# Negative-edge masks of a signed graph-attention layer, made for two chunks in one VectorE instruction, with six mask buffers

**Profile.** One profiled execution on the slowest core, in us unless ns is written; L12 is line 12 of the kernel. 1 busy time (PEld: TensorE's weight loads), 2 busy tenths in 40 slices (PEclk: granted clock), 3 DMA queues, 4 the chain that ended last, 5 costly groups with the idle time before them and its releaser, 6 DMA issues.

```text
span 1332.6 us, 10848 instructions
## 1 busy us (share of the span) xinstructions
PE 1151.7 (86%) x3144; PEld 484.4 (36%) x3144; DVE 1137.5 (85%) x1372; ACT 1089.7 (82%) x1692; POOL 84.7 (6%) x81
## 2 busy tenths in 40 slices
PE   5989999999880888897987889889889888989996
PEld 4323333333230333343433333334344333434443
DVE  3278889887947999999999999999999999997573
ACT  4478998988846999899889889989888988996660
POOL 0000110000300000000200010001000100000010
PEclk9989999999895999999999999989899999999998
DMA  8987889888784344444434334434534534333210
GB/s 307 301 311 282 289 306 315 299 288 291 254 275 161 110 158 150 141 157 152 158 135 158 127 134 181 151 134 149 181 104 158 190 111 150 129 126 117 102 48 16
DMA packets 76850, 243.42 MB, mean 183 GB/s; under 512 B 12608, under 2 KB 22208, under 8 KB 71280
## 3 DMA queue, kind: packets, MB, share of 16 engines
q1 hardware_dynamic: 76784, 242.67, 51.9%
HBM read 238.25 MB, written 4.39 MB: 182 GB/s over the span
## 4 chain that ended last, share of the span: by engine, by line
PE 30%; ACT 25%; DVE 24%; issue 16%; DMA 3%; SPq 1%; DVEq 0%; POOL 0%; POOLq 0%; ACTq 0%
ACT weights L589 14%; PE ps_all L675 12%; PE ps_all L758 10%; ACT logits L569 9%; DVE products L1037 9%; DVE logits L933 8%; DVE holes L918 3%; PE ps_all L690 2%; DMA row_sb<-in_adj 2%; PE ps_all L705 2%; DMA chunks<-in_adj_t 1%; ACT masks L527 1%; ACT shift L567 1%; PE ps_all L707 1%; PE ps_all L782 1%
## 5 line engine op out<-in xcount | busy, mean ns | idle before, releaser
L758 PE MATMUL ps_all<-products,x_sb 128*128 128x512 f32 x1536 | 703.5, 610 | 138.0 <-DVE products L1037 137.5
L589 ACT ACTIVATE weights<-neg_max_bc,e_col 128x512 f32<-128x512 f32 x768 | 488.0, 707 | 29.0 <-DVE products L1037 29.0
L1037 DVE TENSOR_TENSOR products<-weights,chunks 128x1536 f32<-128x1536 f32 x256 | 447.4, 1765 | 50.8 <-PE ps_all L758 32.6
L758 PEld LDWEIGHTS ps_all<-products,x_sb 128*128 128x128 f32 x1536 | 288.8, 193 | 543.5 <-issue 363.3
L569 ACT ACTIVATE logits<-logits,shift 128x2048 f32<-128x2048 f32 (+3 forms) x204 | 358.7, 1758 | 6.6
L933 DVE CUSTOM_DVE_ANT_0 logits<-holes,neg_e_bc,neg_max 128x2048 f32<-128x2048 bf16 (+3 forms) x159 | 318.0, 2005 | 1.9
L675 PE MATMUL ps_all<-chunks,x_sb 128*128 128x512 f32 x512 | 254.6, 624 | 0.9 <-DMA chunks<-in_adj_t 0.9
L527 ACT ACTIVATE masks<-chunks 128x1024 bf16<-128x1024 f32 x128 | 131.0, 1044 | 41.7 <-DMA chunks<-in_adj_t 31.8
L933 DVE CUSTOM_DVE_ANT_0 logits<-holes,neg_e_bc 128x512 f32<-128x512 bf16 (+3 forms) x96 | 140.5, 1480 | 7.8 <-DMA neg_e_bc<-neg_e 6.8
L675 PEld LDWEIGHTS ps_all<-chunks,x_sb 128*128 128x128 f32 x512 | 90.7, 193 | 104.9 <-issue 103.4
L503 POOL TENSOR_TENSOR chunks<-chunks,keep_sb 128x128 f32<-128x128 f32 x68 | 66.7, 1003 | 748.7 <-DMA chunks<-in_adj_t 748.7
(11 more groups left out here) (102 smaller groups left out, 441.1 us busy)
## 6 DMA issues: line engine op xcount, KB each, us to landing
chunks<-in_adj_t SPq DMA_DIRECT2D x272, 512.0 KB, 4.0
row_sb<-in_adj SPq DMA_DIRECT2D x43, 1024.0 KB, 5.8
row_sb<-in_adj SPq DMA_DIRECT2D x15, 768.0 KB, 5.0
neg_e_bc<-neg_e SPq DMA_DIRECT2D x8, 768.0 KB, 8.6
row_sb<-in_adj SPq DMA_DIRECT2D x12, 512.0 KB, 5.0
neg_max_bc<-stats SPq DMA_DIRECT2D x8, 768.0 KB, 6.1
scale_bc<-stats SPq DMA_DIRECT2D x8, 768.0 KB, 5.0
row_sb<-in_adj SPq DMA_DIRECT2D x15, 256.0 KB, 5.4
```

The lines of the kernel that those rows point to most:

```text
L589: return nc.scalar.activation(weight, neg_max_bc[:, g % 2, k, :], ACT.Sigmoid, bias=e_col[:, column:column + 1])
L758: last = nc.tensor.matmul(ps_u[g % 2][k], x_sb[:, s, :], products[:, c % SETS, k, :], start=(s == 0), stop=(s == TILES - 1))
L1037: nc.vector.tensor_tensor(own, weights[:, c % SETS, :, :], slot.unsqueeze(1).broadcast_to([P, HEADS, W]), ALU.mult)\
```

**Timings so far.**

- time, median of 3 runs: 1335.51 us (1333.12 to 1336.61)
- the profiled execution's own time: 1334.46 us, its span 1332.6 us
- PE / DVE / ACT busy: 1151.7 / 1137.5 / 1089.7 us (86 / 85 / 82% of the span)
- DMA: 243.42 MB, mean 183 GB/s
- mask instruction on VectorE (L859): 128 times, 443 ns on average, 55.6 us
- mean granted TensorE clock: 0.965

**Reference program.**

```python
def _gat_head(h, node_adj, edge_adj, W, a):
    hW = h @ W
    hp = (node_adj > 0).astype(hW.dtype) @ hW
    hm = (node_adj < 0).astype(hW.dtype) @ hW
    e_plus = leaky_relu(concatenate([hp, hm], axis=1) @ a, ALPHA)[:, 0]
    e_minus = leaky_relu(concatenate([hm, hp], axis=1) @ a, ALPHA)[:, 0]
    att = where(edge_adj > 0, e_plus[None, :], NEG_INF)
    att = where(edge_adj < 0, e_minus[None, :], att)
    att = softmax(att, axis=1)
    return att * edge_adj @ hW
# adj without its diagonal is node_adj_norm and edge_adj_norm
node_support = node_adj_norm @ h
edge_output = _gru_cell(node_support, h, edge_Wih, edge_Whh, edge_bih, edge_bhh)
edge_support = (sum of _gat_head over the three heads) / HEADS
node_output = _gru_cell(edge_support, h, node_Wih, node_Whh, node_bih, node_bhh)
y = de[:, None] * edge_output + dn[:, None] * node_output
out = _layernorm(x + y)
```

**Modification.** One VectorE instruction now compares the signs of two chunks, 2n and 2n+1, with zero. It is issued in the odd slot, after the signs of both are there, and raises `masks_ready` by two. The even slots have no mask instruction on VectorE. There are six mask buffers instead of four, which ScalarE may fill as `chunk_done` allows (`chunk_done` of n - 5 instead of n - 3), and the unused region `gap` is gone. The ring of chunks stays at six.

```diff
-RING, MASKS, SETS = 6, 4, 3
+RING, MASKS, SETS = 6, 6, 3
...
-
-GAP = 896
...
-            sb1("gap", [P, GAP])
...
-                def lower_mask(n):
+                def lower_masks(n):
+
+                    pair = slice((n - 1) % MASKS, (n - 1) % MASKS + 2)
                     dve.wait_ge(signs_ready, n + 1)
-                    nc.vector.tensor_scalar(masks[:, n % MASKS, 1, :, :], masks[:, n % MASKS, 0, :, :], 0.0, None, ALU.is_lt)\
-                      .then_inc(masks_ready, 1)
+                    nc.vector.tensor_scalar(masks[:, pair, 1, :, :], masks[:, pair, 0, :, :], 0.0, None, ALU.is_lt)\
+                      .then_inc(masks_ready, 2)
...
-                    if slot < A_SLOTS:
-                        lower_mask(slot)
+                    if slot < A_SLOTS and slot % 2 == 1:
+                        lower_masks(slot)
```

**Estimate beforehand.** TensorE was taken to bound phase one from 100 to 300 us. Saving of 3 us and added lateness of 1 us summed to -2 us, inside the spread of the runs: 1333.5 us, range 1325 to 1342.

**After the run.** Slower: a run takes 1.3% more time than it did.

The change made the kernel slower: 1354.73 us median of 6 runs (1349.46 to 1355.38), against 1335.89 us for the kernel before over its 6 runs (1333.12 to 1336.66). The ratio is 1.0134, 95% interval 1.0119 to 1.0148.

The account below looks back on a forecast made before the run.

Parts of the forecast that it names:

- TensorE bounds phase one and a shorter VectorE list buys nothing by itself: Phase one, 100 to 300 us: TensorE is the bound, so only its mask waits count, 15.8 us in 12 waits.
- VectorE is relieved of 9.7 us: VectorE in phase one: 64 of 128 mask instructions go, each saving a fixed 0.152 us, 9.7 us in all.
- some 3 us of it would show: TensorE's mask waits and the end of phase one: about 3 us of VectorE's saving shortens the kernel.
- the added lateness costs 1 us net: Even chunks' masks come about one slot (2.2 us) later; stalls enlarge the others' lead, so about 1 us net is lost.
- the rival: Phase one: lead never rebuilt, about ten even chunks each stall TensorE some 0.8 us, about 1342 us; chance of slower 0.23.
- the two further buffers remove little: ScalarE's waits for a mask buffer: only 2.0 us in all to remove, and the chunk ring stays at six.

**Why the prediction was wrong.**

The prediction was 1333.5 us, no change that counts; the measured time was 1354.73 us, outside its range.

**The main cause.** The even chunk's mask comes too late for TensorE, which bounds phase one. TensorE's waits for masks rose from 19.6 to 38.4 us, and TensorE instructions before phase two took 4.7 us longer besides. With six buffers but one mask instruction for each chunk the kernel took 1336.05 us (ratio 1.0), so it is the pairing alone. Two things make the mask late. The first is the row work of the even slot, now ahead of it in VectorE's list: with two separate masks in the odd slot, each waiting only for its own signs, the kernel still took 1345.64 us, and with unpaired masks merely moved behind their own slot's row work 1346.47 us. The second is the wait for the odd chunk's signs: with two separate masks that both wait for them the kernel took 1349.66 us, about 4 us more. It becomes dominant when the row work is taken from in front of it: with the pair at the head of the even slot the kernel took 1385.57 us, VectorE idling 108.4 us for signs and ScalarE 108.2 us for VectorE's minima. The last 5 us, from 1349.66 to 1354.73, go with the wide instruction; they are hardly clear of the noise, and their cause is not shown.

**That TensorE bounds phase one and a shorter VectorE list buys nothing by itself: right from 100 to 300 us, for which it was said.** TensorE was busy 98.67 and 100.00 us of each 100 there.

**That VectorE is relieved of 9.7 us: nearly twice too much.** The mask instructions' own time fell by 10.6 us, from 55.6 to 45.0, close to the forecast. But on VectorE an instruction's recorded time overlaps with the start of the next, which began 0.338 us after a narrow mask instruction that took 0.443, and 0.605 us after a wide one that took 0.706 (medians of the starts, means of the durations). VectorE's whole busy time fell by 5.3 us.

The Trainium skill ("VectorE: DVE Perf Modes", the section on the TRN2 errata) says that a fixed latency is paid once for each instruction, so that large tiles amortize it, and gives 693 ns for a bf16 copy of 2048 elements. The trace agrees: the wide mask took 706 ns against 443 for half the width.

**That some 3 us of it would show: wrong.** TensorE's waits for masks, where it was to come from, doubled instead. TensorE's wait for `pm_sb` did fall from 5.3 to 1.8 us, but not through the saving: with the same 128 narrow instructions as before, moved behind the row work, it was 2.5 us, and with two narrow ones in the odd slot 1.2 us.

**That the added lateness costs 1 us net, because a stall enlarges the lead of the others: this step failed.** The lateness was named rightly, about one slot (2.28 us in the median), but the lead that it was to be taken from was never measured. In the trace before, the masks of the 64 even chunks were ready only 1.44 us ahead of TensorE in the median, and 38 of them had a shorter lead than the lateness. After the change TensorE waited 26 times instead of 14, and 18.8 us more. The lead won by a stall does not last either: waits recur in every stretch of phase one, with VectorE busy only 74.58 us of the 100 from 200 to 300 us. VectorE and ScalarE wait for each other's results in their own order of work, so free time on VectorE is not lead over TensorE. The sum of TensorE's waits for masks did not show this lack: from 200 to 300 us there was no such wait before, and there were 4.5 us after, since a lead of less than one slot was enough for single masks. What sets the lead in the end (the chunk ring of six, or the two engines' lists) was not tried.

**That the rival would give about 1342 us: the mechanism was right, the size under half.** It counted ten stalls of 0.8 us, where 38 even chunks had too little lead. It also left out that TensorE's instructions take longer when the clock falls: the granted clock from 200 to 300 us was 0.95 instead of 1.00, and of the 512 support matmuls 19 took more than 0.9 us, instead of 11.

**That the two further buffers remove little: right.** ScalarE's wait for a mask buffer had been 2.0 us, and six buffers alone changed nothing.

**What to carry to other kernels.**

Before two small instructions on an in-order engine are merged, ask what the consumer of the first one loses: it now waits for the second one's input and for all that stood between the two. Measure the lead in the trace, as the time from the end of the first instruction to the start of its consumer, one by one, and compare it with the delay. The consumer's waits do not give it: here a stretch without a single wait had leads too short for the merge. On this evidence a mask, copy or cast that feeds the bounding engine belongs at the head of its slot, by itself. Here the saving on VectorE, which did not bound the stretch, brought nothing that could be seen. To size such a saving, compare the starts of neighbouring instructions and not their durations, which overlap.

**What the runs showed of the hardware that was not expected.**

Short stalls of TensorE can cost more than their length. In the kernel after the change its instructions took 6.5 us more in all than before (1158.2 against 1151.7), with the same instructions. The longest stall is not what costs it: behind it the 128x512 fp32 support matmul took 1.22 us instead of 0.59, the lower of the clock's two levels (1.2 GHz against 2.4), but four of them took 3.78 us behind the wait of 6.17 us after the change and just as long behind that of 3.80 us before. What is new are three slow stretches behind much shorter waits, of 1.49, 1.17 and 1.91 us. Two of them in the view of TensorE's timeline:

```profile
197.18 0.40 PE L687 MATMUL ps_all<-masks,u_all 128*32 128x512 bf16 x4 [1.49 <-DVE masks L858]
197.50 1.05 PE L717 MATMUL ps_all<-eye_sb,e_rows 7*128 7x7 f32 x8
198.49 3.48 PE L672 MATMUL ps_all<-chunks,x_sb 128*128 128x512 f32 x4
...
276.52 0.40 PE L687 MATMUL ps_all<-masks,u_all 128*32 128x512 bf16 x4 [1.91 <-DVE masks L858]
276.85 3.34 PE L672 MATMUL ps_all<-chunks,x_sb 128*128 128x512 f32 x4
```

With the 2.91 us behind the wait of 1.17 us these three groups took 3.8 us more than at 1.98 us each, about the 3.6 us that the support matmuls gained. But not every such wait has this price. With two narrow instructions, each waiting only for its own signs:

```profile
269.60 0.40 PE L687 MATMUL ps_all<-masks,u_all 128*32 128x512 bf16 x4 [1.37 <-DVE masks L858]
269.93 1.98 PE L672 MATMUL ps_all<-chunks,x_sb 128*128 128x512 f32 x4
```

In that kernel TensorE stalled almost as long as in the one where both wait for both signs (33.9 us for masks against 35.5), but its instructions took 1152.2 us against 1158.3; this is about the difference between the spans of the two profiled executions, 1342.8 and 1348.7 us. With single masks behind the row work TensorE waited 32.2 us and its instructions took 1152.6 us. So the sum of the stalls alone does not say what they cost, and what decides which of them bring the clock down was not tried.

The Trainium skill ("TensorE: Matmul & The Clock Gate", Part 1, on the clock gate) says that the array's clock has two levels, 1.2 and 2.4 GHz, and drops to the lower one when the engine has been idle. The matmul durations of 1.22 and 0.59 us agree with the two levels. That the clock drops when the engine has been idle fits the slow matmuls behind waits of 1.17 to 6.17 us, while those behind one wait of 1.37 us stayed fast.
